# Another order for the input loads, and for the products between them, in an S4 and routed-attention kernel

## The diff under test

SyncE's queue now begins with s4in, then the short rows (`which`, `pos_emb`, bias), text chunk 2, the transform's tables and the zero lags, and only then the other text. ScalarE's queue begins with s4c, both image halves and the weight `wT`; its text chunks 2 and 3 come after the two exponentials, 4 and 5 after the square. Three embeddings instead of two stand ahead of the spectrum's products. The 30 unread products wait until the fourth set's moments are made. The last 8 columns are split: VectorE 4, ScalarE 3, GpSimd 1.

```diff
-ACT_ROWS = {0: (16, 24), 1: (32, 42), 2: (0, 9), 3: (48, 56)}
-POOL_ROWS = {0: (24, 32), 1: (42, 48), 2: (9, 16), 3: (56, 64)}
-DVE_ROWS = (64, 72)
+ACT_ROWS = {0: (16, 24), 1: (32, 42), 2: (0, 9), 3: (48, 56), 4: (64, 67)}
+POOL_ROWS = {0: (24, 32), 1: (42, 48), 2: (9, 16), 3: (56, 64), 4: (67, 68)}
+DVE_ROWS = (68, 72)
...
             sp.dma_start(s4in[:, :, :], a["s4in"]).then_inc(s["s4in"], 16)
-            sp.dma_start(s4c[:, :], a["s4c"]).then_inc(s["s4in"], 16)
-            def text(c):
-                load_text(sp, c, 0)
-
-            sp.dma_start(wT, a["wT"]).then_inc(s["img"], 16)
-            sp.dma_start(img[:, 0:KC // 2], a["img"][:, 0:KC // 2]).then_inc(s["img"], 16)
-            for c in (2, 3):
-                text(c)
...
-            for c in (4, 5):
-                text(c)
+            load_text(sp, 2, 0)
...
-            for c in (1, 6, 7, 8):
-                text(c)
+            for c in (3, 4, 5, 1, 6, 7, 8):
+                load_text(sp, c, 0)
...
             pe.wait_ge(s["img"], 48)
-            for j in range(2):
+            for j in range(3):
                 embed(j)
...
-            for j in range(2, 6):
+            for j in range(3, 6):
                 embed(j)
...
             pe.wait_ge(s["const"], 80)
+            pe.wait_ge(s["var"], len(SETS) - 1)
             idle_products(WARM, 7)
...
-            act.dma_start(img[:, KC // 2:KC], a["img"][:, KC // 2:KC]).then_inc(s["img"], 16)
-            for c in (2, 3):
-                load_text(act, c, 1)
+            act.dma_start(s4c[:, :], a["s4c"]).then_inc(s["s4in"], 16)
+            for k in range(0, KC, KC // 2):
+                act.dma_start(img[:, k:k + KC // 2], a["img"][:, k:k + KC // 2]).then_inc(s["img"], 16)
+            act.dma_start(wT, a["wT"]).then_inc(s["img"], 16)
             act.wait_ge(s["s4in"], 32)
...
-            for c in (4, 5):
+            for c in (2, 3):
                 load_text(act, c, 1)
             act.wait_ge(s["er"], 1)
             fn(er2, er, ACT.Square).then_inc(s["er2"], 1)
-            for c in (1, 6, 7, 8):
+            for c in (4, 5, 1, 6, 7, 8):
                 load_text(act, c, 1)
```

## The program it belongs to

```python
h = _L0_tok_ref(x, W, b, pos_emb)            # 16 tokens a sequence: patches @ W.T + b + pos_emb
h = jnp.concatenate([h, txt], axis=1)        # (64, 144, 256)
h = h + s4(layernorm(h), log_dt, ..., D)     # k from its spectrum, causal convolution, SiLU
h = h + routed_block(layernorm(h), ...)      # 17 of 144 rows: attention and FFN; the others pass
# s4 kernel, L = 64:
cauchy = 1.0 / (z[None, None, :] - w[:, :, None])
r = einsum('abhn,hnm->abhm', v, cauchy) * dt
k_f = r00 - r01 * r10 / (1 + r11);  k = irfft(k_f * 2 / (1 + omega), n=L)
```

## The kernel as it stood

| | us |
|---|---|
| median of 3 runs | 430.56 |
| the profiled execution: its time / its span | 434.55 / 432.3 |
| all of the span before the convolution's first product | 92.2 |
| the convolution's 1,024 products in the chain of waits | 39.72 |
| landing time of the image halves: from ScalarE's queue / from SyncE's | 8.0 / 20.9 |
| 12.6 MB of inputs: DMA engines full until about | 49 |
| s4in / s4c, issue to landing | 6.0 / 10.6 |
| row statistics of one chunk on VectorE | 2.6 |

### One profiled run, no edit

The page is one execution under the profiler, slowest core; times in us unless marked ns, Lnnn a source line. Parts: engine busy times, 40 slices in busy tenths (PEclk is TensorE's granted clock), DMA queues, the critical chain, the costliest instruction groups (busy, mean ns, idle before and its releaser), DMA issues.

```text
span 432.3 us, 9073 instructions
## 1 busy us (share of the span) xinstructions
PE 290.1 (67%) x3656; PEld 234.3 (54%) x3656; DVE 297.7 (69%) x774; ACT 196.5 (45%) x476; POOL 127.8 (30%) x134
## 2 busy tenths in 40 slices
PE   0058999349992000469489674588999799899890
PEld 0036778349991000349366364366687568668670
DVE  1892869837657999889897669768449935845312
ACT  1150405657875777594546230544705460540510
POOL 0850405520004998927519200000003000300303
PEclk9997999859997555586695997889999999989996
DMA  8999705803209892199950030000000000000000
GB/s 245 303 263 242 141 8 223 361 2 117 86 3 269 231 383 91 33 244 356 371 196 0 2 100 4 0 2 0 2 3 29 0 2 2 27 3 2 27 2 26
DMA packets 10834, 47.50 MB, mean 110 GB/s; under 512 B 3196, under 2 KB 6439, under 8 KB 7591
## 3 DMA queue, kind: packets, MB, share of 16 engines
q1 hardware_dynamic: 7737, 24.84, 19.6%
q10 hardware_dynamic: 944, 10.49, 7.9%
q0 software_dynamic: 2112, 11.61, 6.9%
HBM read 26.80 MB, written 21.10 MB: 111 GB/s over the span
## 4 chain that ended last, share of the span: by engine, by line
PE 44%; DVE 35%; ACT 7%; DMA 7%; issue 5%; SPq 1%; POOL 1%; DVEq 0%; ACTq 0%; POOLq 0%
PE psum L472 9%; PE psum L638 7%; DMA work<-in_b 7%; PE psum L627 6%; DVE st L1064 5%; PE psum L411 5%; PE psum L608 3%; DVE vec L907 3%; DVE st L1021 2%; DVE h L1188 2%; PE psum L593 2%; DVE work L1230 2%; PE psum L525 2%; DVE work L1232 2%; ACT h L816 1%
## 5 line engine op out<-in xcount | busy, mean ns | idle before, releaser
L1467 POOL DMA_INDIRECT out_rows<-work,small x16 | 15.9, 991 | 171.4 <-DVE work L1328 168.1
L472 PE MATMUL psum<-work 64*64 64x72 f32 x1024 | 39.7, 334 | 12.4 <-DVE work L1050 12.4
L472 PEld LDWEIGHTS psum<-work 64*64 64x64 f32 x1024 | 39.5, 213 | 12.7 <-issue 12.7
L1423 POOL TENSOR_TENSOR work<-h,rwb 128x1024 f32<-128x1024 f32 x15 | 34.7, 2342 | 31.2 <-DVE h L1055 31.2
L411 PE MATMUL psum<-work 128*128 128x256 f32 x96 | 27.0, 438 | 23.0 <-DMA work<-in_img 23.0
L627 PE MATMUL psum<-h 128*128 128x272 f32 x128 | 33.1, 414 | 6.3 <-ACT h L779 6.3
L411 PEld LDWEIGHTS psum<-work 128*128 128x128 f32 x96 | 20.3, 219 | 28.4 <-DMA work<-in_img 23.0
L779 ACT ACTIVATE work<-psum 128x256 f32<-128x256 f32 (+1 forms) x40 | 15.0, 383 | 42.4 <-PE psum L565 31.0
L1055 DVE TENSOR_TENSOR h<-h,work 128x1152 f32<-128x1152 f32 x16 | 21.6, 1357 | 18.0 <-ACT work L733 17.9
L638 PE MATMUL psum<-h,work 128*128 128x272 f32 x128 | 32.7, 402 | 0.0
L478 PE MATMUL psum<-vec,ident 128*64 128x72 f32 x4 | 0.7, 342 | 46.8 <-DVE vec L1079 46.8
(11 more groups left out here) (250 smaller groups left out, 718.5 us busy)
## 6 DMA issues: line engine op xcount, KB each, us to landing
out_rows<-h SPq DMA_DIRECT2D x18, 512.0 KB, 6.8
h<-in_txt ACTq DMA_DIRECT2D x8, 512.0 KB, 21.2
h<-in_txt SPq DMA_DIRECT2D x8, 512.0 KB, 17.5
work<-in_img ACTq DMA_DIRECT2D x1, 1536.0 KB, 8.0
work<-in_img SPq DMA_DIRECT2D x1, 1536.0 KB, 20.9
h<-in_w SPq DMA_DIRECT2D x1, 1024.0 KB, 5.0
work<-in_w SPq DMA_DIRECT2D x1, 1024.0 KB, 5.3
work<-in_wT SPq DMA_DIRECT2D x1, 768.0 KB, 13.6
```

The source lines that it names most:

```text
L472: ins = mm(o, toep[h, ch // UCH % UHELD, :, ch % UCH], xn[h, :, ch], start=True, stop=True)
L1423: pool.tensor_tensor(rw_products[:, p, :], h0[:, p, :], row1(rwb[:, :], RW_TILE), ALU.mult).then_inc(s["rwprod"], 1)
```

## Expected

The unread products, ending at 88.9 us after rows ready at 83.2, would set the convolution's start, 3.3 us earlier; 430.6 less 3.3 and a little for an earlier image gave 427 us, 423 to 431.5 in 8 of 10 cases.

## On the chip

The edit cost 1.1% of the run time.

The changed kernel takes 436.07 us (median of 17 runs, 432.33 to 440.45) against 430.56 for the kernel before (17 runs); the ratio is 1.0113, 95% interval 1.0085 to 1.014. It is slower by about 5 us. The ratio leaves out runs more than 1.5% above the fastest of the same kernel. The profiled execution took 435.95 us, its span 433.5.

The account below looks back on a forecast made before the run.

Parts of the forecast that it names:

- a slow start: Unread products on TensorE: after some 15 idle us they start at half clock, adding 2.3 us to 13.2.
- VectorE's chain, released by the transform and by the last embedding, moves by as much: VectorE's statistics: they move 8.0 us earlier with TensorE's work, fourth set's moments at 73.4 instead of 81.4.
- TensorE's first part: Start of the kernel: three embeddings from 23.5 to near 36 us, spectrum's products at 40 instead of 44.3.
- must arrive: Loads at the start: the same bytes are still needed, 3.9 MB sharing engines with SyncE's text; image at 23 to 24 us.
- The adverse case that was named: Loads: SyncE's text halves the image queue's rate, weight at 30, unread products end at 95.4, 434 us; no separate chance given.
- the split of the last 8 rows: End of the row statistics: dividing the last 8 rows, 2.69 us before, saves another 1.0 us.
- a warm clock gave the convolution nothing: Convolution: its pace at clock 0.50 is that of the whole stage, 1,024 in 39.7 us, so no gain.

Follow-up runs that it names:

- lags_behind: The changed kernel, wait of the unread products included, with SyncE's half of text chunk 3 moved ahead of the zero lags alone; 435.49 us, ratio 1.0131.
- even_tables: lags_behind with the transform tables' middle load of 31 rows split into 16 and 15 rows; 425.78 us, ratio 0.9808.

## Review

### Why the prediction was wrong

The prediction was 427 us, faster by 3.3 us and a little more; the measured median is 436.07.

- **The main cause.** The change made the 30 products that nobody reads wait until the fourth set of row statistics had its moments. They ran from 82.85 to 98.2 us while the last rows were ready at 92.1, and the convolution began at 98.2 instead of 92.2. With that wait alone taken out of the changed kernel, the convolution began at 92.3 and the time was that of the kernel before (ratio 0.9974, 0.991 to 1.0038); with that wait alone put into the kernel before, the convolution began at 98.4 and the ratio was 1.0169 (1.0094 to 1.0245).
- **This was foreseen as a mechanism and sized rightly.** The prediction had the products at 13.2 us plus 2.3 for a slow start, 15.5; they took 15.4, at a mean clock of 0.85. It said that they would set the start of the convolution.
- **The step that failed** was the time from which they run: that "VectorE's chain, released by the transform and by the last embedding, moves by as much", 8.0 us, so that the fourth moments would be made at 73.4. They were made at 82.7, 1.3 us later than before. That miss of 9.3 us is the whole miss of the start of the convolution (98.2 for 88.9), and the time missed by 9.1. TensorE's first part went better than forecast: embeddings from 20.95 (forecast 23.5), the spectrum's sums at 37.4 (forecast 40). But VectorE makes the statistics of text chunks 2 and 3 before it copies the spectrum, and SyncE's half of chunk 3 landed at 42.5 us, 30.8 before. So the copy came at 46.0, where the sums were ready at 37.4. The prediction had treated the text as bytes that "must arrive" and never asked when these two chunks would.
- **A second part of the same step.** The forecast had TensorE go from embedding to transform without a gap. It stood idle for 8.0 us for VectorE's result, the granted clock then was 0.50 to 0.55, and transform and next embedding took 8.4 us where they had taken 4.7. So the transform began 2.3 us earlier than before and the last embedding still ended 1.3 us later; the moments came 14.7 us behind it, as in every profile.
- **Why the chunk was late.** With it ahead of the transform's tables, it landed at 19.7 us, so bandwidth was not the reason. With only the zero lags (252 packets) moved behind it, it still landed at 42.4. With one load of the tables, 31 rows of 516 bytes, cut into 16 and 15 as well, it landed at 28.5, and the kernel took 425.78 us, ratio 0.9808 (0.9742 to 0.9874). In the run before that split, two thirds of the tables' 97 rows moved within 4 us and the rest at nearly 2 in a microsecond until 33.4 us; 31 of the 32 steps of the chunk's semaphore had come by 27.7 us and the last came at 42.4. With two loads the crawl is gone: all 97 rows had begun by 17.35 us. In the changed kernel itself the lags delayed eight more steps, to between 37.6 and 39.2 us, so it took both edits to bring the chunk forward. That the 31 rows lay on one DMA engine is the author's inference from these numbers.
- **Counts and bytes.** From 28 to 32 us SyncE's queue moved 98 packets and ScalarE's 97, 0.21 MB against 0.64. In the changed kernel the short rows of the crawl began 0.67 us apart (median), one or at most two at a time, where one 8 KB packet of ScalarE's queue took 0.61 us and one short row 0.06. So a row's cost there is estimated at one long packet, and no run shows it directly.
- **The adverse case that was named** had the right lever and the wrong cause: weight landing late, products ending at 95.4, 434 us. The weight landed early at 20.9; it was the text that was late, the products ended at 98.2, and the time was 436. Its chance was put too low, because both of its parts hung on when loads land, which was taken from totals and not from the order on each queue.
- **Right, too:** the split of the last 8 rows saved 1.1 us (2.69 to 1.58), hidden behind the unread products in the changed kernel; and a warm clock gave the convolution nothing: 39.7 us at clock 1.00 from the start, 39.7 in the changed kernel without the wait at a mean of 0.97, 39.7 before at 0.94. The convolution's "1,024" are records, of 512 products; the forecast used their pace alone, so this changes nothing in its sum.
- **The gain was there.** With the text chunk ahead of the short rows and without the wait, the convolution began at 86.3 us and the ratio was 0.9802 (0.9726 to 0.9878).

What stays open: that the 31 rows lay on one engine is inferred from their pace, from the packets that came behind them and from the semaphore's one late step, since the records do not name the engine; why six times in the crawl two short rows began 0.06 to 0.07 us apart; and whether the spread of 9 us in the stretch behind the convolution (287.8 to 297.0 us over eight profiles of the same instructions) follows the granted clock, which is seen in two profiles only and was not tested. The kernel with the 31 rows split and without the wait was not run.

### What to carry to other kernels

When loads are put in another order, list for every queue what its consumers read first, in their own program order, and look for short loads ahead of it. In this kernel 31 of 32 steps of a chunk's semaphore had come at 27.7 us and its reader waited for the last until 42.4, and 31 short rows that met another queue's long rows began 0.67 us apart. Try such a table cut in two, which here brought the chunk at 28.5, or where the other queue is nearly empty, where here 555 packets passed in 3 us. Products that only keep a clock warm belong in a gap that ends before the next operand is ready; the stage behind them must first be shown to run faster at the higher clock, which this one, at 39.7 us for a mean of 0.94 and of 1.00, does not.

### What the runs showed of the hardware

- A 16 KB load of 31 rows held the text chunk behind it in its queue for 14 us (landed at 42.4 us with it, in lags_behind, and at 28.5 with 16 and 15 rows, in even_tables), though 31 of the 32 steps of the chunk's semaphore had come by 27.7.
- With both queues full, the counts of packets were about equal and the bytes were not: 97 against 98 packets in 4 us, 0.64 against 0.21 MB, in the changed kernel; 72 against 72 in 3 us, 0.49 against 0.22 MB, in the kernel before.
- TensorE's small products (64x64 by 64x72, float32) kept their pace at half clock: 104 records in the first 4 us at 0.50, 105 at 1.00, and 39.7 us for all 1,024 records whether the clock's mean was 0.94, 0.97 or 1.00. The 128x256 products did not: 12 records of the changed kernel took 5.11 us at a mean of 0.55 and 2.86 at 1.00.
